# Attention heads of a decoder kernel: products over 64 rows, keys and queries laid out through DRAM, a ring of three score banks

## The diff under test

The softmax layers get a function of their own. q and k of two groups are transposed once, split in three parts with channels on the partitions, stored to DRAM by six DMAs and read back by four as finished stacks, two heads in the two halves of the partitions. Score products contract the 64 rows of one half (`tile_position`), so keys are held once. Only the shifted query stacks are still transposed on TensorE; GpSimd builds them and the shift, and masks the weights after the exponential. Scores, shifted stacks and outputs share a ring of three banks (0, 1, 7); more score steps run ahead, and the loops are unrolled. Weight columns, scales and rotation tables are reordered to match, so the constants are wider, and two tensors are filled at the start of the program. The diff, cut to its core:

```diff
+        self.side = 1 if kind == "square" else 2
...
+def softmax_heads(core, cfg, qk, v, attn):
+    nc, sig = core.nc, core.sig
+    turned, high_done, rest_done = sig("sa_turned"), sig("sa_high"), sig("sa_rest")
+    mid_done, low_done = sig("sa_mid"), sig("sa_low")
+    parts_out = sig("sa_parts_out")
+    laid_out = [sig(f"streamed{i}") for i in range(3)]
+    ring_full, max_done, shift = sig("sa_ring"), sig("sa_max"), sig("sa_shift")
+    q2_ready, st_done, stack_q = sig("sa_q2"), sig("sa_scores_T"), sig("sa_stack_q")
+    exp_done, masked, pv_done = sig("sa_exp"), sig("sa_masked"), sig("sa_pv")
+    o_copied, o_done, inv_done = sig("sa_o_copied"), sig("sa_o_done"), sig("sa_inv")
+    pool_chain, filled, v_ready = sig("pool_chain"), sig("sa_filled"), sig("sa_v")
...
+    AHEAD = 8 if cfg.causal else 10
+    RING = (0, 1, 7)
+    stacks = nc.dram_tensor(f"{cfg.name}_stacks", (GROUPS // 2, 2, PARTS, 2, P // 4, SEQ), BF16).ap()
+    PLACES = (((0, 3, 1), (3, 2, 1), (5, 1, 1)), ((1, 3, 2), (2, 2, 2), (0, 1, 1)))
+    Q_HIGH, Q_MID, Q_LOW = (1, 3, 5), (2, 4), 0
...
+        def score_steps():
+            steps = []
+            for qt in range(TPB):
+                width = (qt + 1) * P if cfg.causal else SEQ
+                heads = [[h] for h in range(GH)] if width > BANK // 2 else [[half, 2 + half] for half in range(2)]
+                steps += [(qt, some, width) for some in heads]
+            return steps
+        def steps_at(g, u):
+            if u <= 3:
+                first, last = [AHEAD + n * (S - AHEAD) // 3 for n in (u - 1, u)]
+                return [(g + 1, i) for i in range(first, last)] if g + 1 <= LAST else []
+            first, last = [n * AHEAD // (U - 3) for n in (u - 4, u - 3)]
+            return [(g + 2, i) for i in range(first, last)] if g + 2 <= LAST else []
+        def ring_order():
+            order = [("scores", 0, i) for i in range(S)] + [("scores", 1, i) for i in range(AHEAD)] + [("q2", 0, 0)]
+            for g in range(GROUPS):
+                for u in range(1, U + 1):
+                    order += [("scores", *step) for step in steps_at(g, u)]
+                    if u == 5 and g > 0:
+                        order.append(("out", g - 1, 0))
+                    if u == 6 and g < LAST:
+                        order.append(("q2", g + 1, 0))
+            return order + [("out", LAST, 0)]
...
+        def wait_emptied(pe, item):
+            if place[item] < 3:
+                return
+            kind, g, i = order[place[item] - 3]
+            if kind == "scores":
+                pe.wait_ge(max_done.handle, max_done.at(g * S + i + 1))
+            elif kind == "q2":
+                pe.wait_ge(q2_ready.handle, q2_ready.at(g + 1))
+            else:
+                pe.wait_ge(o_done.handle, o_done.at(g + 1))
...
+        def heads_of(turned, g, pair, half):
+            return turned[rows_of(half), g // 2 % 3, g % 2, pair, :]
+        def store_part(sp, p, n):
+            for kq in range(2):
+                first, count, step = PLACES[1 - kq][n]
+                rows = split[kq * STACK:(kq + 1) * STACK, p, n:n + 1, :].to_broadcast([STACK, count, SEQ])
+                places = stacks[p, kq, first:first + (count - 1) * step + 1:step, :, :, :]
+                sp.dma_start(places.rearrange("i h r s -> (h r) i s"), rows).then_inc(parts_out.handle, 16)
+        def lay_out(sp, p):
+            for kq, turned in enumerate((qT, kT)):
+                for half in range(2):
+                    at = half * STACK
+                    sp.dma_start(turned[at:at + PARTS * DH, p % 3, :, :, :].rearrange("p g a s -> p (g a s)"),
+                                 stacks[p, kq, :, half].rearrange("i (d e) s -> i d (e s)", d=DH))\
+                      .then_inc(laid_out[p % 3].handle, 16)
+        def stack_queries(pool, link, p, half):
+            if p >= 2 and half == 0:
+                wait_filled(pool, ("q2", 2 * p - 3, 0))
+            src = qk[:, p, :, half * 32:half * 32 + 32].rearrange("p t (d e) -> p t e d", d=DH)
+            to = stack[p % 2][:, :, :, :, half, 0:PARTS * DH].rearrange("p t g a (i d) -> p t (g a) i d", d=DH)
+            left = rest[half][:, :, :, :]
+            link(pool.tensor_copy(to[:, :, :, Q_HIGH[0], :], src))
+            for i in Q_HIGH[1:]:
+                pool.tensor_copy(to[:, :, :, i, :], to[:, :, :, Q_HIGH[0], :]).then_inc(stack_q.handle, 1)
+            link(pool.tensor_tensor(left, src, to[:, :, :, Q_HIGH[0], :], ALU.subtract))
+            link(pool.tensor_copy(to[:, :, :, Q_MID[0], :], left))
+            pool.tensor_copy(to[:, :, :, Q_MID[1], :], to[:, :, :, Q_MID[0], :]).then_inc(stack_q.handle, 1)
+            pool.tensor_tensor(to[:, :, :, Q_LOW, :], left, to[:, :, :, Q_MID[0], :], ALU.subtract)\
+                .then_inc(stack_q.handle, 1)
+        def make_shift(pool, link, g):
+            pool.wait_ge(max_done.handle, max_done.at((g + 1) * S))
+            top, left = maxes[g % 2][:, :, :], shift_rest[:, :, :]
+            high, mid, low = [stack[g // 2 % 2][:, :, g % 2, :, :, SHIFT + i].rearrange("p t a h -> p t (a h)")
+                              for i in range(3)]
+            link(pool.tensor_scalar(top, top, -1.0, None, ALU.mult))
+            link(pool.tensor_copy(high, top))
+            link(pool.tensor_tensor(left, top, high, ALU.subtract))
+            link(pool.tensor_copy(mid, left))
+            pool.tensor_tensor(low, left, mid, ALU.subtract).then_inc(shift.handle, 1)
+        def mask_weights(pool, g, u):
+            kt, pair = divmod(u, 2)
+            pool.wait_ge(exp_done.handle, exp_done.at(g * U + u + 1))
+            at = probs[(g * TPB + kt) % 3][:, 2 * pair:2 * pair + 2, kt * P:(kt + 1) * P]
+            pool.affine_select(at, at, [[0, 2], [1, P]], ALU.is_ge, 0.0, base=0, channel_multiplier=-1)\
+                .then_inc(masked.handle, 1)
+        def pool_group(pool, link, g):
+            for u in range(1, U + 1):
+                if u == 4 and g < LAST:
+                    make_shift(pool, link, g + 1)
+                if cfg.causal and u < U:
+                    mask_weights(pool, g, u)
+                if cfg.causal and u == U and g < LAST:
+                    mask_weights(pool, g + 1, 0)
+                if u == 2 and g < LAST:
+                    take_v(pool, g + 1)
+                if u == 6 and (g + 3) // 2 < GROUPS // 2:
+                    stack_queries(pool, link, (g + 3) // 2, (g + 1) % 2)
+        def turn(pe, p):
+            for t in range(TPB):
+                last = pe.transpose(core.bank[2 + p][:, t * P:(t + 1) * P], qk[:, p, t, :], core.ident)
+            last.then_inc(turned.handle, 1)
+        def shifted_T(pe, g):
+            pe.wait_ge(stack_q.handle, stack_q.at(2 * STACKED * (g // 2 + 1)))
+            pe.wait_ge(shift.handle, shift.at(g + 1))
+            wait_emptied(pe, ("q2", g, 0))
+            out = two_bytes(ring_bank(("q2", g, 0)))
+            for pair in range(2):
+                for t in range(TPB):
+                    last = pe.transpose(out[:, pair, t * P:(t + 1) * P], stack[g // 2 % 2][:, t, g % 2, pair, :, :],
+                                        core.ident_bf)
+            last.then_inc(ring_full.handle, 1)
+        def scores(pe, g, i):
+            item = ("scores", g, i)
+            qt, heads, width = score_steps()[i]
+            if i == 0:
+                p = g // 2
+                pe.wait_ge(laid_out[p % 3].handle, laid_out[p % 3].at((p // 3 + 1) * LAYOUTS * 16))
+            wait_emptied(pe, item)
+            half = heads[0] % 2
+            tile = dict(tile_position=(half * STACK, 0))
+            for n, h in enumerate(heads):
+                out = ring_bank(item)[:, n * width:(n + 1) * width]
+                last = pe.matmul(out, heads_of(qT, g, h // 2, half)[:, qt * P:(qt + 1) * P],
+                                 heads_of(kT, g, h // 2, half)[:, 0:width], start=True, stop=not cfg.causal, **tile)
+                for part in range(2 if cfg.causal else 0):
+                    at = width - P + part * STACK
+                    last = pe.matmul(out[:, at:at + STACK], core.mask_halves[rows_of(half), part, :],
+                                     core.ident_halves[rows_of(half), :], start=False, stop=part == 1, **tile)
+            last.then_inc(ring_full.handle, 1)
+        def scores_T(pe, g, u):
+            kt, pair = divmod(u, 2)
+            if u == 0:
+                pe.wait_ge(q2_ready.handle, q2_ready.at(g + 1))
+                if g == 0:
+                    pe.wait_ge(rest_done.handle, rest_done.at(GROUPS // 2))
+            if g > 0 or u >= 2:
+                pe.wait_ge(exp_done.handle, exp_done.at(g * U + u - 1))
+            q_from = first_query(kt)
+            for half in range(2):
+                last = pe.matmul(core.bank[2 + 2 * (u % 2) + half][:, 0:SEQ - q_from],
+                                 heads_of(kT, g, pair, half)[:, kt * P:(kt + 1) * P],
```

(166 more changed lines are left out.)

154 lines of the change are left out of this document (131 added, 23 removed).

## What the kernel has to compute

```python
# layers 0 and 3 are causal, layer 2 is not; q, k, v: (2, 512, 16, 8)
s = einsum("bqhd,bkhd->bhqk", q, k) * scale
if causal: s = where(k_index <= q_index, s, -inf)
o = einsum("bhqk,bkhd->bqhd", softmax(s), v)
x = residual + o.reshape(2, 512, 128) @ Wo
```

## Baseline

| | us |
|---|---|
| median of three runs | 1149.0 (1147.57 to 1149.57) |
| the profiled execution's own time | 1148.75 |
| span of the trace | 1146.7 |
| TensorE busy, matmuls (weight loads) | 806.7 (485.0) |
| VectorE busy | 654.9 |
| ScalarE busy | 516.5 |
| GpSimd busy | 266.4 |

### Its profile

The page is one execution under the profiler, slowest core; times in us unless marked ns, Lnnn a source line. Parts: engine busy times, 40 slices in busy tenths (PEclk is TensorE's granted clock), DMA queues, the critical chain, the costliest instruction groups (busy, mean ns, idle before and its releaser), DMA issues. The chain is left out here.

```text
span 1146.7 us, 17141 instructions
## 1 busy us (share of the span) xinstructions
PE 806.7 (70%) x5453; PEld 485.0 (42%) x5506; DVE 654.9 (57%) x1801; ACT 516.5 (45%) x742; POOL 266.4 (23%) x477
## 2 busy tenths in 40 slices
PE   2598847797328779899967988863549987726660
PEld 1355433644113338577742333241325544526660
DVE  5777546511775444311148878468687673755683
ACT  3466623220139944322214777622337663306671
POOL 0422026100132111000013211020033301337663
PEclk9799977699659999799986999985579997958895
DMA  7000000000000000111000000000000000034742
GB/s 278 1 1 1 1 1 1 1 1 1 0 0 1 1 1 1 47 38 37 27 1 0 1 1 0 1 1 1 1 1 2 2 0 1 4 123 138 182 123 75
DMA packets 20524, 31.42 MB, mean 27 GB/s; under 512 B 2725, under 2 KB 11941, under 8 KB 20105
## 3 DMA queue, kind: packets, MB, share of 16 engines
q1 hardware_dynamic: 18472, 26.50, 7.1%
q0 software_dynamic: 1984, 4.07, 1.8%
HBM read 27.48 MB, written 3.08 MB: 27 GB/s over the span
## 5 line engine op out<-in xcount | busy, mean ns | idle before, releaser
L637 ACT ACTIVATE l_attn_probs<-psum 128x1024 f32<-128x1024 f32 (+3 forms) x256 | 195.9, 786 | 106.4 <-PE psum L568 65.9
L670 DVE TENSOR_REDUCE l_attn_maxes<-psum 128x1 f32<-128x512 f32 (+2 forms) x320 | 189.4, 631 | 62.4 <-PE psum L545 39.4
L541 PE MATMUL psum<-l_attn_kT,l_attn_qT 128*128 (+4 forms) x366 | 108.1, 340 | 18.3 <-DVE l_attn_maxes L670 12.5
L501 PE MATMUL psum<-ident_bf,l_attn_stack 128*128 128x128 bf16 x704 | 60.0, 234 | 79.1 <-DVE l_attn_stack L458 54.4
L583 PE MATMUL psum<-l_attn_probs,l_attn_v_now 128*32 128x512 f32 (+3 forms) x1024 | 105.6, 485 | 5.7 <-DVE l_attn_probs L708 4.5
L564 PE MATMUL psum<-l_attn_q2T,l_attn_kT 128*128 128x512 bf16 (+3 forms) x358 | 94.7, 326 | 3.1 <-ACT l_attn_probs L637 1.2
L138 POOL TENSOR_TENSOR rstd<-var_eps,minus_half 128x4 f32<-128x4 f32 x24 | 24.6, 1023 | 306.0 <-DVE var_eps L124 306.0
L644 ACT COPY l_attn_kT<-psum 64x1024 bf16<-64x1024 bf16 (+1 forms) x64 | 64.4, 1006 | 60.6 <-PE psum L501 59.4
L501 PEld LDWEIGHTS psum<-ident_bf,l_attn_stack 128*128 128x128 bf16 x704 | 46.6, 105 | 98.2 <-issue 78.9
L146 PE MATMUL psum<-constants,x_normed 128*128 128x128 f32 x96 | 30.1, 459 | 79.7 <-DVE x_normed L129 79.7
L156 ACT COPY x_normed_T<-psum 128x512 f32<-128x512 f32 x24 | 14.1, 586 | 127.7 <-PE psum L146 127.7
(11 more groups left out here) (314 smaller groups left out, 1626.0 us busy)
## 6 DMA issues: line engine op xcount, KB each, us to landing
l_ffn_w_up<-in_l_up SPq DMA_DIRECT2D x31, 256.0 KB, 4.2
l_ffn_w<-in_l_w SPq DMA_DIRECT2D x16, 256.0 KB, 2.7
l_ffn_w_down<-in_l_down SPq DMA_DIRECT2D x31, 129.0 KB, 3.2
w_l_ffn<-in_l_ffn SPq DMA_DIRECT2D x1, 1474.0 KB, 15.9
constants<-in_consts SPq DMA_DIRECT2D x1, 1366.0 KB, 7.0
l_ffn_y<-l_ffn_answers SPq DMA_DIRECT2D x4, 256.0 KB, 3.6
w_context<-in_context SPq DMA_DIRECT2D x1, 792.0 KB, 11.7
w_l_ffn<-in_l_ffn SPq DMA_DIRECT2D x1, 768.0 KB, 16.5
```

The lines of the kernel that those rows point to most:

```text
L501: last = pe.transpose(transposed(bank)[:, pair, t * P:(t + 1) * P], stack[p][:, t, slot + 2 * pair:slot + 2 * pair + 2, :], core.ident_bf)
L541: last = pe.matmul(out, queries_of(g, h // 2, slice(qt * P, (qt + 1) * P)), keys_of(g, h % 2, h // 2, slice(None), slice(0, width)), start ...
L637: act.activation(probs[kt % 2][:, 2 * pair:2 * pair + 2, q_from:SEQ], src, ACT.Exp if softmax else ACT.Square, scale=cfg.scale).then_inc(e ...
L670: dve.tensor_reduce(maxes[:, qt, h:h + heads], core.bank[i % 2][:, 0:heads * width].rearrange("p (h w) -> p h w", h=heads), AXIS.X, ALU.ma ...
```

## A guess before measuring

TensorE was taken to set the pace in the causal stages, and its busy time less transposes to bound a plain group at 12.5 us. Sum: 1149 - 29 - 30 + 12 + 3 = 1105 us, range 1075 to 1138.

## Measured

Faster: a run takes 3.4% less time than it did.

The changed kernel takes 1110.8 us, median of four runs (1105.84 to 1111.46), against 1149.3 us; the ratio is 0.9657 with a 95% interval of 0.963 to 0.9683. The profiled execution took 1105.84 us, its span is 1104.1 us, 42.6 us less than before; it was the fastest of its kernel, so the traces differ by 4 us more than the medians do.

What follows compares the result with a forecast made beforehand.

Steps and rivals of the forecast that it cites:

- The groups: Eight groups in each of three stages: 29 us saved in the plain stage, 30 us in the two causal ones.
- loosens the alternation: Plain stage: products and maxima alternate over two banks, and a third bank eases this; no size given.
- the forecast 12.5 us a group: Plain group: TensorE's 13.90 us less 1.4 us for transposes leaves 12.5 us, above VectorE's 10.2 us of maxima.
- the 3.6 us put on each: Plain stage: each of eight groups falls from 16.08 to 12.5 us, 29 us saved in all.
- Mask products gone: Causal groups: mask products leave TensorE, helping take a group from 9.1 us busy to 9.9 us with waits; no separate size.
- 11.75 us: First causal stage before the change: time of a group, with TensorE busy 10.5 us of it and setting the pace.
- 9.9 forecast: Causal group after the change, waits included, 9.9 us: 16 x 1.85 = 30 us saved.
- VectorE's relief: In the groups, stack copies and the shift come off VectorE; no separate size given.
- the 1.4 us that the prediction put on the transposes: Per group, 16 transposes of raw stacks at 85 ns each leave TensorE, 1.4 us.
- The starts: Each stage's start: DRAM way out and back and more maxima before the first shift add 4 us, 12 us in all.
- The program's start: Start of the program: larger constants and two memsets add 3 us, an estimate without a row.
- The strongest way to slower: Causal groups: GpSimd's in-order mask, stack and shift operations could hold a group at 13.5 us, ending about 1163 us; slower 0.10.

## Review

### Why the prediction was right, and where two of its terms were wrong

The main cause of the gain, the largest single part of it and the one without which next to nothing is left, is the third bank for score products. With scores put back on two banks, and nothing else changed, the kernel took 1147.5 us against 1110.8 us for the whole change and 1149.3 us before: 28.4 us went in the groups of heads and 9 us at the layers' starts. In a round of the layer without a mask (four maxima, with the products for one tile of keys) two banks make TensorE's weight loads stand 1.06 and 0.51 us, and its products 0.56 and 0.21 us, before score products until VectorE has reduced a bank; values and weighted scores wait behind, and VectorE then idles 0.81 us. With three banks one such wait is left, 0.84 and 0.35 us. Over a group of that layer VectorE is busy 10.39 us in both kernels and idle 3.4 us with two banks, 1.9 us with three. Two rounds of a group's four take 2.70 us where they took 3.30; in the other two, where shifted stacks and outputs hold a place in the ring, it is 3.63 against 3.89 us and no difference.

The bank isn't all that the groups save. They take 75.8 us less after the change, and with two banks 47.4 of these remain; they do little more than pay for the layers' starts and the other losses below, 36.9 us and the 9.

The forecast, 1105 us with a range of 1075 to 1138, held the measured 1110.8 us, and so did its direction, but it came so close by luck: it saved 17 us too little in the groups and lost 18 us too little elsewhere.

- **The groups.** The prediction saved 59 us in the 24 groups, 30 in the two causal layers and 29 in the layer without a mask. Between the first and last exponentials of each layer 303.0 us were measured before and 227.2 after, 75.8 us less: 51.2 in the causal layers and 24.6 in the other. It took the pace from TensorE's busy time less the transposes that go, and of the third bank it only said that it "loosens the alternation", with no number. The term that was mis-sized is that of the causal layers. Each put back alone, two score banks cost their groups 16.5 us, both products in one half 12.5, and shift and copy on VectorE 11.4; in the layer without a mask it is 12.0, 7.3 and 2.5 us. In that layer the forecast 12.5 us a group is met (12.33), but not for the reason given: TensorE is busy 10.8 us of it, not 12.5. Its saving stays under 29 us because not all eight groups saved the 3.6 us put on each: before the change, too, the last ones took less, 14.3 and 9.1 us.
- **What it did not see at all.** Products over the two 64-row halves run at once. Two products of 512 columns start every 0.22 us; with both put in the same half they took 0.44 us and the kernel 1125.5 us, so with all else as changed this is worth 15 us. The Trainium skill, "TensorEngine Tiling (Array Packing)", section "Key Properties", says that different tiles can load weights and multiply in parallel; the trace agrees.
- **The causal layers.** "Mask products gone" was counted as a gain. It isn't: with the weights' mask on TensorE again, in two products within the 64 rows, the kernel took 1113.6 us, which can't be told from 1110.8, and a group 8.93 us in place of 8.83. Nor was 11.75 us the pace of a group before: this mean holds the light last groups, and those in the middle took about 13.1 us. They now take 8.83, against 9.9 forecast.
- **VectorE's relief.** With the shift and the copy of shifted queries back on VectorE the kernel took 1122.9 us, 12 us more. These gains don't add: two score banks, both products in one half, and shift and copy on VectorE cost 36.7, 14.7 and 12.1 us alone and 52.2 together (1163.0 us). Of the 75.8 us, 32.7 remain even then. They are left to the raw stacks' transposes and copies that went, the score steps that run further ahead and the unrolled loops; none of these was tried alone. In the layer without a mask TensorE's busy time in a middle group is 12.4 us in that kernel and was 13.9 before, about the 1.4 us that the prediction put on the transposes.
- **The starts.** 4 us a layer were forecast; it was 8.6. From the stage's start to the first score product it takes 16.6, 15.7 and 15.8 us in place of 9.4, 9.8 and 9.4: six stores need 4 us to issue, four loads 3 us, and the loads land more than 5 us after their last issue. The rest, 2 us a layer, is the larger lead of maxima before the first exponential. Holding the next pair's stores back until the loads had landed left the kernel at 1108.4 us and brought the first products 1.0, 0.5 and 0.0 us forward, so the way itself is long; it is hardly crowded.
- **The program's start.** 3 us were forecast, 5.9 came. By the trace, which alone speaks here, two fills of 32 partitions on VectorE, 5.18 us each, end at 13.83 us, and the constants' casts and the first normalisation wait for the second; GpSimd's two end at 11.27 us.
- **Not in the sum.** The new order of channels puts the eight channels of a head four elements apart, and VectorE's operations over 1,024 elements with that pattern take 1.96 to 2.07 us where they took 1.22 or 1.23: six of them in the SiLU layer's normalisation of heads, 4.6 us of the 5.2 us lost between the program's first normalisation and that layer's heads. That the order is the cause is read from the two traces; no run puts it back.
- **The strongest way to slower**, GpSimd setting the pace of causal groups at 13.5 us, did not come: a mask takes 0.41 us, not 0.67, GpSimd is busy 45.9 of 69.1 us, and of TensorE's idle time 8.3 us in both causal layers together are put down to it.

So the count is: 75.8 us saved in the groups, 25.8, 5.9 and 5.2 us lost at the layers' starts, the program's start and on the way to the first layer's heads, and some 3.7 us of small gains between, make the 42.6 us by which the traces differ (the medians differ by 38.5).

### What to carry to other kernels

Where one engine fills banks and another empties them, and the filling engine also has other work in the same queue, count the banks first: read in the timeline how long the filler stands before a bank and what stands behind it. Here one bank more was worth 36.7 us of the 38.5 that the whole change gained, and next to nothing in a round in which something else held it. Take each part back alone and all together, too: parts that cost 63.5 us one by one cost 52.2 together. And price a new way through DRAM at the start of each stage, where nothing else can run, apart from its cost in the steady state.

### What the runs showed of the hardware

Full-height products between half-height ones are dear. With the mask as 16 products over 128 rows a group, a causal group took 12.88 us in place of 8.83 at full clock, and the kernel 1176.4 us at best; with the same mask in products within the 64 rows it took 8.93 and 1113.6 us. Weights of the other height came 0.26 us after the start of a product of 384 columns, which take 0.16 us, and 0.15 us after one of 128 columns, which take 0.05 us: about 0.10 us for each change, estimated from these rows and from 0.22 us for 512 columns. The Trainium skill, "TensorEngine Tiling (Array Packing)", section "Key Properties", says that a change of tiling mode drains TensorE; the trace agrees, and gives the size.

In the traced execution of the kernel with the full-height mask, which took 1199.9 us, the granted clock was 0.50, its 1.2 GHz level, from the first exponential at 72 us to 136 us, while TensorE shows as busy in all 64.2 us, and a group took 21.1 us; it stood at 1.00 from 152 to 178 us, with the same sequence of products. Full occupation in the records did not bring the higher clock there; why it came when it did was not tried, and the two faster executions, 1176.4 and 1188.4 us, have no trace to compare.
